# A fused Mamba and mixture-of-experts layer: the opening's loads and weight roundings moved, the five engine orders redrawn

## The diff under test

The loads are issued in another order: the raw gate weights and the shared gate weights go ahead of nine small tensors, the up weights follow these, and the down weights go behind the first loads of B. The semaphore of four raw loads becomes two, one for gate and one for up. VectorE rounds both sets and makes both rests before the statistics of batch 1 and before dt of batch 0; the diagonal matrices of D are made after u. TensorE and ScalarE wait for the small tensors later (ahead of the first use of them instead of ahead of the convolution). ScalarE loads its exponential table right behind the two silus of the convolution, and the two silus of z of batch 0 come after the first softplus and after unit 4. The orders of all five engines are drawn up anew: the opening and the closing throughout, the iteration in a few places. Arithmetic and the tiles are the same.

```diff
-        EARLY, RAW, LATE = 9, 4, 1 + NSH
+        EARLY, RAW, LATE = 9, 2, 1 + NSH
...
+                raw_weights(wg, w_gate, swg, s_gate, gate_loaded)
+                for to, of in small:
                     sp.dma_start(to, of).then_inc(early_loaded, 16)
...
+                raw_weights(wu, w_up, swu, s_up, up_loaded)
...
             def opening():
-                load_x(1); store_bc(0); load_b(0, 0); load_c(0, 0); load_b(0, 1); load_c(0, 1); load_xres(0)
-                load_c(0, 2); load_b(0, 2); load_c(0, 3); load_b(0, 3); store_bc(1); load_x(2); load_b(1, 0)
...
+                load_xres(0); load_x(1); store_bc(0); load_b(0, 0); load_c(0, 0); load_b(0, 1); load_c(0, 1)
+                load_b(0, 2); late_weights(); load_c(0, 2); load_b(0, 3); load_x(2); load_c(0, 3); store_bc(1)
...
# ScalarE
+            def load_exponentials():
+                table(EXP_LOG)
+
             def silu_conv(b, h):
                 table(SILU)
                 acte.wait_ge(xi_ps, NH * b + h + 1)
+                if b + h == 0:
+                    acte.wait_ge(early_loaded, 16 * EARLY)
...
-                normalize_x(0); take_xnT(0); silu_conv(0, 0); silu_conv(0, 1); silu_z(0, 0); take_xproj(0)
-                silu_z(0, 1); take_dt(0, 0); softplus_log(0, 0); normalize_x(1); discount(0, 0); take_dt(0, 1)
...
+                normalize_x(0); take_xnT(0); silu_conv(0, 0); silu_conv(0, 1); load_exponentials()
+                take_xproj(0); take_dt(0, 0); softplus_log(0, 0); silu_z(0, 0); discount(0, 0); discount(0, 1)
+                take_dt(0, 1); discount(0, 2); softplus_log(0, 1); discount(0, 3); discount(0, 4)
+                silu_z(0, 1); discount(0, 5); discount(0, 6); normalize_x(1); discount(0, 7); discount(0, 8)
...
# VectorE
+            def round_gate():
+                dve.wait_ge(gate_loaded, 16 * RAW)
+                V.tensor_copy(s_gate_hi[:], s_gate).then_inc(hi_ready, 1)
+                V.tensor_copy(w_gate_hi[:], packed(w_gate)).then_inc(hi_ready, 1)
+
+            def round_up():
+                dve.wait_ge(up_loaded, 16 * RAW)
+                V.tensor_copy(s_up_hi[:], s_up).then_inc(hi_ready, 1)
+                V.tensor_copy(w_up_hi[:], packed(w_up)).then_inc(hi_ready, 1)
...
-                stats_x(0); weave_taps(); round_weights(); stats_x(1); rest_of_first_weights(); make_dt(0, 0)
-                add_relu(0, 0); make_u(0, 0); rest_of_last_weights(); scan(0, 0); scan(0, 1); times_c(0, 0)
...
+                stats_x(0); weave_taps(); round_gate(); rest_of_gate(); round_up(); rest_of_up(); stats_x(1)
+                make_dt(0, 0); add_relu(0, 0); make_u(0, 0); skip_diagonals(); scan(0, 0); scan(0, 1)
...
# TensorE
-                    pe.wait_ge(early_loaded, 16 * EARLY)
                     pe.wait_ge(w_taps_ready, 1)
                     pe.wait_ge(zeros_ready, 1)
+
+            def small_weights(b):
+                if b == 0:
+                    pe.wait_ge(early_loaded, 16 * EARLY)
...
             def project_x(b):
+                small_weights(b)
...
-                project_z(0, 1); project_dt(0, 0); start_y(0, 0); project_dt(0, 1); transpose_xn(1)
...
+                project_dt(0, 0); project_dt(0, 1); start_y(0, 0); project_z(0, 1); transpose_xn(1)
```

More of the change, by code:

```diff
@@ L270, in _ @@
                     sp.dma_start(to, of).then_inc(taps_loaded, 16)
[L271 to L278, removed]
-                    sp.dma_start(to, of).then_inc(early_loaded, 16)
@@ L280, in _ @@
[L280 to L287, removed]
@@ L288, in _ @@
-            sp.dma_start(w_down[:], wd.rearrange("e r h -> (e r) h").rearrange("(p j) h -> p j h", p=P))\
-              .then_inc(late_loaded, 16)
+                small = ((cb[:], conv_b.rearrange("(h p) -> p h", p=P)),
+                         (w_x[:], halves(W_x)), (w_dt[:], W_dt),
+                         (bdt[:], b_dt.rearrange("(h p) -> p h", p=P)),
+                         (a_exp[:], halves(A_log)),
+                         (w_z[:], W_in[:, DI:2 * DI]),
+                         (d_skip[:], D.rearrange("(h p) -> p h", p=P)),
+                         (w_out[:], halves(W_out)),
+                         (gate[:], gate_w.rearrange("e m -> m e")))
@@ L291, in store_bc, with late_weights @@
+            def late_weights():
+                for j, n in enumerate(SHARED):
+                    sp.dma_start(s_down[0:n, j, :], swd[P * j:P * j + n, :]).then_inc(late_loaded, 16)
+                sp.dma_start(w_down[:], wd.rearrange("e r h -> (e r) h").rearrange("(p j) h -> p j h", p=P))\
+                  .then_inc(late_loaded, 16)
             def store_bc(b):
@@ new lines, in opening @@
+                times_c(0, 23); times_c(0, 25); bu(1, 1); times_c(0, 29); add_relu(1, 1); bu(1, 2)
+                times_c(1, 1); scales_x(2); bu(1, 3); scales_o(0); bu(1, 4); bu(1, 5); times_c(1, 5); bu(1, 6)
+                make_u(1, 1); scales_x1(0); bu(1, 7); times_c(1, 9); bu(1, 8); bu(1, 9); times_c(1, 13)
+                bu(1, 10); bu(1, 11); bu(1, 12); times_c(1, 17); bu(1, 13); bu(1, 14); times_c(1, 21)
+                times_c(1, 23); bu(1, 15); add_relu(2, 0); make_u(2, 0); times_c(1, 25); bu(2, 0); bu(2, 1)
@@ new lines, in opening @@
+                weigh(0, 3); weigh(0, 4); times_c(1, 29); bu(2, 2); weigh(0, 5); bu(2, 3); bu(2, 4)
+                weigh(0, 6); scales_x(3); times_c(2, 1); weigh(0, 7); bu(2, 5); scales_o(1); add_relu(2, 1)
+                weigh(0, 8); weigh(0, 9); bu(2, 6); bu(2, 7); scales_x1(1); times_c(2, 5); weigh(0, 10)
+                make_u(2, 1); weigh(0, 11); times_c(2, 9); bu(2, 8); bu(2, 9); weigh(0, 12); times_c(2, 13)
+                times_c(2, 17); weigh(0, 13); bu(2, 10); bu(2, 11); bu(2, 12); scales_f(0); times_c(2, 21)
@@ L438, in iteration @@
+                bu(2, 13); add_relu(3, 0); make_u(3, 0); bu(2, 14); times_c(2, 23); times_c(2, 25)
+                weigh(1, 3); bu(2, 15); weigh(1, 4); bu(3, 0); times_c(2, 29); bu(3, 1); weigh(1, 5); bu(3, 2)
+                weigh(1, 6); times_c(3, 1)
             def iteration(i):
@@ L485, in closing @@
             def closing():
[L486 to L496, removed]
+                bu(7, 3); weigh(5, 7); bu(7, 4); add_relu(7, 1); bu(7, 5); times_c(7, 5); scales_o(6)
+                weigh(5, 8); bu(7, 6); weigh(5, 9); make_u(7, 1); bu(7, 7); weigh(5, 10); bu(7, 8)
+                weigh(5, 11); scales_x1(6); weigh(5, 12); bu(7, 9); weigh(5, 13); times_c(7, 9)
+                times_c(7, 13); bu(7, 10); scales_f(5); bu(7, 11); bu(7, 12); times_c(7, 17); bu(7, 13)
+                times_c(7, 21); bu(7, 14); times_c(7, 23); weigh(6, 3); times_c(7, 25); weigh(6, 4); bu(7, 15)
+                weigh(6, 5); weigh(6, 6); times_c(7, 29); weigh(6, 7); weigh(6, 8); weigh(6, 9); scales_o(7)
+                weigh(6, 10); scales_o(8); scales_x1(7); weigh(6, 11); scales_x1(8); weigh(6, 12)
+                weigh(6, 13); scales_f(6); weigh(7, 3); weigh(7, 4); weigh(7, 5); weigh(7, 6); weigh(7, 7)
+                weigh(7, 8); weigh(7, 9); weigh(7, 10); weigh(7, 11); weigh(7, 12); weigh(7, 13); weigh(8, 3)
+                scales_f(7); weigh(8, 4); weigh(8, 5); weigh(8, 6); weigh(8, 7); weigh(8, 8); weigh(8, 9)
+                weigh(8, 10); weigh(8, 11); weigh(8, 12); weigh(8, 13); scales_f(8)
             opening()
@@ new lines, in opening @@
+                discount(0, 23); discount(0, 24); discount(0, 25); discount(0, 26); discount(0, 27)
+                silu_z(1, 0); discount(0, 28); take_yT(0, 0); discount(0, 29); discount(0, 30); take_dt(1, 1)
+                discount(0, 31); softplus_log(1, 1); discount(1, 0); discount(1, 1); discount(1, 2)
+                discount(1, 3); discount(1, 4); silu_z(1, 1); take_yT(0, 1); discount(1, 5); normalize_x(2)
+                discount(1, 6); normalize_o(0); discount(1, 7); take_xnT(2); discount(1, 8); discount(1, 9)
@@ new lines, in opening @@
+                silu_tile(0, 7); silu_tile(0, 8); silu_z(2, 1); discount(2, 4); take_yT(1, 1); discount(2, 5)
+                normalize_x(3); discount(2, 6); discount(2, 7); discount(2, 8); silu_tile(0, 9)
+                normalize_o(1); silu_tile(0, 10); take_xnT(3); silu_tile(0, 11); discount(2, 9)
+                discount(2, 10); discount(2, 11); silu_conv(3, 0); silu_tile(0, 12); discount(2, 12)
+                discount(2, 13); discount(2, 14); normalize_x1(1); discount(2, 15); silu_conv(3, 1)
@@ new lines, in opening @@
+                silu_tile(0, 13); discount(2, 16); take_x1T(1); take_xproj(3); discount(2, 17)
+                discount(2, 18); discount(2, 19); discount(2, 20); router_exp(1); silu_tile(1, 0)
+                silu_tile(1, 1); take_w_feat(1); silu_tile(1, 2); discount(2, 21); take_dt(3, 0)
+                discount(2, 22); softplus_log(3, 0); discount(2, 23); normalize_f(0); discount(2, 24)
+                silu_tile(1, 3); silu_z(3, 0); discount(2, 25); discount(2, 26); discount(2, 27)
+                discount(2, 28); silu_tile(1, 4); take_yT(2, 0); silu_tile(1, 5); discount(2, 29)
```

(127 more changed lines are left out.)

279 lines of the change are left out of this document (65 added, 214 removed).

## What the kernel has to compute

```python
def mamba(x):                          # D_INNER 256, D_STATE 16, DT_RANK 64
    xi, z = split(x @ W_in)
    xc = silu(causal_conv4(xi, conv_w) + conv_b)
    dt_r, B, C = split(xc @ W_x)       # 64, 16, 16 columns
    dt = softplus(dt_r @ W_dt + b_dt)
    A = -exp(A_log)
    for t in range(512):               # h is 256 x 16
        if t % 32 == 0: h = stop_gradient(h)
        h = exp(dt[t, :, None] * A) * h + dt[t, :, None] * B[t] * xc[t, :, None]
        y[t] = (h * C[t]).sum(-1)
    return ((y + xc * D) * silu(z)) @ W_out

def moe(x):                            # 8 experts of width 176, top 2; shared width 352
    w = softmax(x @ gate_w.T), the two largest kept and normalised, else 0
    routed = sum_e w[:, e] * ((silu(x @ wg[e]) * (x @ wu[e])) @ wd[e])
    return routed + (silu(x @ swg) * (x @ swu)) @ swd

x = x + LN(mamba(LN(x)))
x = x + LN(moe(LN(x)))
```

## The kernel as it stood

| | before |
|---|---|
| measured median | 659.28 us |
| profiled execution, its own time | 658.61 us |
| its span in the trace | 656.7 us |
| PE, DVE, ACT, POOL busy | 579.8, 601.8, 521.8, 582.3 us |
| input u B on POOL, line 403, 128 of them | mean 2,389 ns |
| scan on DVE, line 867, into PSUM (184) and SBUF (72) | means 1,218 and 1,212 ns |
| table loads on ACT, line 511, 111 of them | mean 1,283 ns |
| PE busy in the last 57 us (600 to 657) | 49.06 us |

### One profiled run, no edit

One profiled execution on the slowest core, in us unless ns is written; L12 is line 12 of the kernel. 1 busy time (PEld: TensorE's weight loads), 2 busy tenths in 40 slices (PEclk: granted clock), 3 DMA queues, 4 the chain that ended last, 5 costly groups with the idle time before them and its releaser, 6 DMA issues. The chain is left out here.

```text
span 656.7 us, 10769 instructions
## 1 busy us (share of the span) xinstructions
PE 579.8 (88%) x3570; PEld 464.2 (71%) x3570; DVE 601.8 (92%) x1121; ACT 521.8 (79%) x803; POOL 582.3 (89%) x408
## 2 busy tenths in 40 slices
PE   7558768879998999999998999999998997899896
PEld 5335655557876886777777776787676786788896
DVE  3889999999999999999999999999999999997543
ACT  2758677899998899898998989898898978775632
POOL 1398999999999999999999999999999999996344
PEclk9769788999999899999999999999999998999998
DMA  8660372174003730166004720156003820100000
GB/s 251 267 277 20 129 299 101 68 280 186 17 5 129 268 150 17 68 225 257 17 12 153 272 114 16 69 225 257 1 4 129 315 103 0 29 5 2 17 1 16
DMA packets 28438, 78.41 MB, mean 119 GB/s; under 512 B 4160, under 2 KB 19680, under 8 KB 20192
## 3 DMA queue, kind: packets, MB, share of 16 engines
q1 hardware_dynamic: 28384, 77.74, 31.7%
HBM read 75.11 MB, written 2.62 MB: 118 GB/s over the span
## 5 line engine op out<-in xcount | busy, mean ns | idle before, releaser
L403 POOL TENSOR_TENSOR hb<-u,b_all 128x1024 f32<-128x1024 f32 x128 | 305.0, 2389 | 9.3 <-DVE u L850 5.6
L867 DVE TENSOR_TENSOR_SCAN s_ps<-s_ps,hb 128x512 f32<-128x512 f32 x184 | 222.1, 1218 | 3.3 <-POOL hb L403 2.3
L585 ACT ACTIVATE s_ps<-dt,a_neg 128x512 f32<-128x512 f32 x256 | 169.8, 685 | 37.7 <-DVE hb L874 27.9
L1193 PE MATMUL y_ps<-ident,hb 128*128 128x128 f32 x1024 | 145.0, 278 | 11.9 <-DVE hb L874 6.1
L1193 PEld LDWEIGHTS y_ps<-ident,hb 128*128 128x128 f32 x1024 | 122.4, 144 | 35.3 <-issue 11.2
L511 ACT ACT_TABLE_LOAD x111 | 142.4, 1283 | 2.7 <-PEq L1472 0.7
L417 POOL TENSOR_TENSOR act<-act,w_feat 128x512 f32<-128x512 f32 (+1 forms) x99 | 114.1, 1157 | 27.4 <-DVE act L946 15.3
L874 DVE TENSOR_TENSOR hb<-s_ps,c_all 128x512 f32<-128x512 f32 x184 | 123.4, 677 | 1.3
L638 ACT ACTIVATE silu_g<-g_ps 128x512 f32<-128x512 f32 (+3 forms) x126 | 69.4, 551 | 48.8 <-PE g_ps L1238 42.0
L946 DVE TENSOR_TENSOR act<-silu_g,u_ps 128x512 f32<-128x512 f32 (+3 forms) x126 | 77.6, 616 | 22.1 <-ACT silu_g L638 11.1
L410 POOL TENSOR_TENSOR hb<-hb,c_all 128x512 f32<-128x512 f32 x72 | 91.8, 1278 | 2.6 <-DVE hb L867 2.6
(11 more groups left out here) (173 smaller groups left out, 901.5 us busy)
## 6 DMA issues: line engine op xcount, KB each, us to landing
b_all<-bc_dram SPq DMA_DIRECT2D x32, 1024.0 KB, 6.8
c_all<-bc_dram SPq DMA_DIRECT2D x32, 1024.0 KB, 4.8
xln<-in_L_attn_x_dram SPq DMA_DIRECT2D x8, 256.0 KB, 2.9
x<-in_L_attn_x_dram SPq DMA_DIRECT2D x8, 256.0 KB, 6.2
out_dram<-y_out SPq DMA_DIRECT2D x7, 256.0 KB, 2.6
c_all<-in_L_ffn_wg_dram SPq DMA_DIRECT2D x1, 704.0 KB, 4.8
c_all<-in_L_ffn_wu_dram SPq DMA_DIRECT2D x1, 704.0 KB, 6.2
w_down<-in_L_ffn_wd_dram SPq DMA_DIRECT2D x1, 704.0 KB, 5.0
```

Of the source, the lines that this page charges most:

```text
L403: G.tensor_tensor(hb[:, n % SLOTS:n % SLOTS + 2], u[:, h].unsqueeze(1).broadcast_to([P, 2, L]), b_all[:, s:s + 2], ALU.mult).then_inc(bu_r ...
L585: A.activation(s_ps[:, n % BANKS], dt[:, h], ACT.Exp, scale=a_neg[:, h, s:s + 1]).then_inc(dA_ready, 1)
L867: V.tensor_tensor_scan(h_of, s_ps[:, n % BANKS], hb[:, n % SLOTS], 0.0, ALU.mult, ALU.add).then_inc(scan_done, 1)
L1193: last = T.matmul(y_ps[:, q], hb[:, n % SLOTS, P * q:P * q + P], ident[:], start=False, stop=(k % NS == NS - 1), is_transpose=True, skip_g ...
```

## Measured

Change in run time: -1.0%.

The kernel after takes 652.78 us (median; 652.35 to 653.38), beside 659.41 us before (659.10 to 661.45) on the same chip: ratio 0.9897, interval 0.9884 to 0.9911, so 6.6 us faster. The profiled execution took 653.38 us with a span of 651.4 us; before it was 658.61 and 656.7 us.

The account below looks back on a forecast made before the run. The prediction took VectorE to bound the kernel once the first scan runs. An earlier start, 3.5 us from tables plus 2.4 us from the collision, made 5.9 us, taken as 5.3 us after counter-effects: 654.0 us, range 650.5 to 657.0 us.

Parts of the forecast that it names:

- The tables off the chain: ScalarE ahead of the first scan: 3.85 us of loads and 0.6 us of silu less, 0.9 us waiting more: about 3.5 us.
- this silu's table loads behind the first softplus: ScalarE: the two later silus add two table loads, 2.6 us, on an engine which has slack.
- The collision of VectorE's rest with GpSimd's first input: Opening: with the rest of the up weights made earlier, GpSimd's first input should take its mean, 2.4 us less.
- The gate weights in front of the taps: Opening loads: gate weights share the DMA engines with the taps, which can hold the convolution for about 1 us.
- A saturated VectorE hands an earlier start on in full: After the first scan VectorE has hardly any slack (busy 63.63 of 64 us), so what counts is when that scan starts.
- The closing, 1 us either way: End of the kernel: the closing's new order moves the time by perhaps 1 us either way.

## Afterwards

### Why the prediction came out in its range, and which of its steps failed

The forecast was 654.0 us, within 650.5 to 657.0; the kernel takes 652.78 us. The total held by luck, because two misses made up for each other: the opening was to give 5.3 to 5.9 us, the redrawn iterations and closing about nothing. The main cause of the gain is in two parts: the new opening, which alone gives 2.4 us (656.43 us, ratio 0.9964), and the redrawn iterations and closing, which alone give 3.1 us (654.96 us, ratio 0.9953). Together that is 5.5 of the 6.6 us; the remainder lies within the intervals, about 1 us to either side for each part. Of the opening one moved call alone, the rest of the up weights made ahead of dt, gives 2.1 us.

**The tables off the chain, 3.5 us: right for the first scan, slightly too large.** ScalarE's last logarithm moved from 27.57 to 24.47 us, 3.1 us; ScalarE waited 1.27 us for the dt product, where 0.9 us had been allowed. With one silu of z and its table loads put back ahead of dt in the new kernel, the first scan came at 33.48 us instead of 30.50 and the kernel took 655.91 us, 3.1 us more. From the first scan to the last norm of batch 0 that kernel took 171.40 us and the kernel after 171.43 us, so this silu's table loads behind the first softplus cost nothing there, as the forecast had it.

**The collision of VectorE's rest with GpSimd's first input, 2.4 us: right.** Between the start of the first input and the first scan lay 4.75 us before and 2.45 us after. With the rest of the up weights moved ahead of dt in the old kernel, and nothing else changed, the first scan came at 33.54 us instead of 35.91, and the kernel took 656.32 us, 2.1 us less than before. Before, the rest of the up weights started at 31.00 us and GpSimd's first input at 31.16 us; the rest took its 2.65 us, and the input 4.65 us, where the median of the 128 inputs is 2.37 us. The scans, with one input in PSUM, took 1.22 us throughout. The Trainium skill, SBUF — State Buffer, section "Who interferes with whom", states that a VectorE instruction with two SBUF inputs and a GpSimd instruction that reads SBUF exclude each other, and that the one that issues second waits. The trace agrees: GpSimd issued second, and its input took 2.28 us longer.

**The gate weights in front of the taps, 1 us lost: it did not come.** The taps were woven 1.15 us later (7.91 for 6.76 us), but the convolution no longer waited for the nine small tensors and started at 9.97 us instead of 10.03. The four roundings and their rests were done at 22.45 us, and VectorE idled 1.09 us ahead of dt at 25.09 us.

**A saturated VectorE hands an earlier start on in full: wrong.** The new opening alone has its first scan at 30.27 us, 5.64 us early, and gains 2.4 us. The busy share of the old order (63.63 of 64 us) was taken as a property of the engine; it belonged to that order. From the first scan to the last norm of batch 0 VectorE idles for 4.99 us in the new order and for 1.99 us in the old one, at nearly the same busy time (166.44 and 167.04 us). The rows show where the new waits may come from. TensorE's timeline of the kernel before:

```profile
38.89 1.11 PE L1193 MATMUL y_ps<-ident,hb 128*128 128x128 f32 x4 [5.61 <-DVE hb L874]
```

and of the kernel after:

```profile
40.90 1.12 PE L1144 MATMUL u_ps<-ident,xln 128*128 128x128 f32 x4 [6.63 <-ACT xln L520]
...
42.23 1.06 PE L1211 MATMUL y_ps<-ident,hb 128*128 128x128 f32 x4
```

ScalarE's timeline of the kernel after:

```profile
54.35 1.28 ACT L515 ACT_TABLE_LOAD   x1
56.66 0.69 ACT L545 ACTIVATE xc<-misc_bank,cb 128x512 f32<-128x512 f32 x1 [1.03 <-PE misc_bank L1162]
57.37 1.28 ACT L515 ACT_TABLE_LOAD   x1
```

GpSimd's waits for TensorE's sums, in the kernel after from 30 to 205 us and in the kernel before from 35 to 205 us:

```profile
POOL hb L407 <- PE y_ps L1211: 7.3, 6, 3.0
```

```profile
POOL hb L403 <- PE y_ps L1193: 3.3, 3, 1.7
```

TensorE's list has the transposes of batch 1 ahead of its first sum of a unit. The new list of ScalarE normalises batch 1 only behind unit 6, so TensorE stands idle for 6.63 us. Its first sum comes 11.7 us behind the first scan (42.23 against 30.50 us), where it came 3.0 us behind it before (38.89 against 35.91 us); all four traces with the new opening have 11.7 us, all four with the old one 3.0 us. From 45 to 60 us TensorE is busy all the time. GpSimd then waits 7.3 us for slots that TensorE has not summed (3.3 us before), and ScalarE waits 1.03 us for batch 1's convolution between two table loads. VectorE waits for discounts right behind, at 59.39 and 62.20 us (1.2 us together); three later waits for discounts, 2.0 us together, are not traced back. That chain is read from the traces and not shown: no run moved the normalisation alone. The loss is a cost of the order and not slack: with a silu and its table loads put back ahead of dt in the new kernel the first scan came 3.0 us later and the kernel took 3.1 us more, and with the rest of the up weights put back behind u 6.7 us later and 6.7 us more.

**The closing, 1 us either way: wrong in size, and the iterations stood in no term.** The new iterations and closing behind the old opening, first scan unmoved at 35.83 us, gave 3.1 us. From the last norm of batch 4 to the end that kernel takes 160.9 us where the kernel before takes 162.6 us, so the closing gives 1.7 us. Between the last norms of batches 0 and 4 that trace leads by 2.2 us more, but in the trace of before TensorE's granted clock was 0.91 from 200 to 220 us and here 1.00; among traces of equal clock the new iterations gain 0.5 to 1.3 us. In the closing TensorE had waited for the router; its waits from 555 to 640 us in the kernel before:

```profile
PE misc_bank L1224 <- ACT o_sb L618: 1.0, 1, 1.0
PE misc_bank L1232 <- DVE o_sb L934: 0.9, 1, 0.9
PE g_ps L1236 <- DVE x1T_lo L894: 0.8, 1, 0.8
```

and in the kernel after:

```profile
PE g_ps L1254 <- ACT silu_g L643: 1.1, 2, 0.6
PE f_ps L1293 <- POOL act L421: 1.0, 1, 1.0
PE y_ps L1198 <- DVE yg L897: 0.4, 1, 0.4
```

The waits of logits, of the transposed weights and of the first gate tile for their inputs (2.7 us together) are gone; in the new list other matmuls stand between the steps of the router.

What this adds up to: the old opening with the one moved call, under the new iterations and closing, takes 652.96 us (ratio 0.9917, interval 0.9894 to 0.9940), which cannot be told from the whole change. The other 3 us by which the full change starts its first scan earlier (30.50 for 33.47 us) are lost again behind it: to the last norm of batch 0 it takes 171.43 us, the kernel with the one call 168.85 us.

### What to carry to other kernels

An earlier start is worth what is left of it at the next saturated stage, so compare the distance from the first scan to a late common event, and not the first scan alone. Where the lists of several engines are redrawn together, split the change by stage: here what a single moved call and the redraw bring cannot be told from what the whole change brings. A gain read from a pair of traces is to be checked against TensorE's clock in them: here 2.2 us shrank to 0.5 to 1.3 us. Keep two-input SBUF work of VectorE away from the moment when GpSimd starts its first input.

### What the runs showed of the hardware

The collision is worse when GpSimd is first. With the rest of the up weights put back behind u in the new kernel, GpSimd started at 27.71 us and the rest at 27.99; it took 4.71 us instead of 2.63, and the first scan came 6.7 us later, not 2.6. The two diagonal products, each with one tensor and one column from SBUF, met GpSimd too: they took 0.48 us together where GpSimd was idle (kernel before), 2.59 us beside its first input (kernel after) and 4.61 us behind the late rest, where each took about as long as one of GpSimd's inputs (2.31 and 2.37 us, median input 2.35 us).

A table load cost no more than its row. Before the change a load began at 24.87 us, took 1.28 us, and the exponential followed at 26.16 us. The Trainium skill, ScalarE: Activation LUTs, section "What ACT_TABLE_LOAD costs", gives about 1.28 us for the load and about 1.38 us more for a drain at every switch to a different set. The load agrees with the trace; the drain is not seen in this kernel, and the measurement decides.
